# Scores of a batch in nine visits instead of ten, with the work beside them placed anew

### Which function is being tuned?

```python
q = feature_map(xn @ Wq)            # 16 heads; 1, x/2, x (x) x / (4 sqrt 2)
k = feature_map(xn @ Wk)
qk = tril(einsum('bhsd,bhtd->bhst', q, k))
out = einsum('bhst,bhtv->bhsv', qk, v) / (denom + EPS) @ Wo
# mixture of experts: 8 experts of 64, two for each token, and a shared one of 128
out += where(sel, mlp_e(xn) * wmean_e, 0);  out += mlp_shared(xn)
return x + attention + moe
```

### What does the change do?

From iteration 1 on a batch's scores come in nine sections: seven of two units and two of three. Units 16 and 19 are written to two of the `ps_x` tiles together, which are now one tensor, and not to `ps_s`. The gate and up products, projections, weighted sums and down products change sections, and the silus and copies of ScalarE with them. The mean weights of the experts, formed once in iteration 1, use another bank and come after the four low parts.

```diff
...
 CHUNKS = NC - 1
 W_PIECES = 4
 
-SECTIONS = SLOTS // 2
+FIRST_SECTIONS = tuple((u, u + 1) for u in range(0, SLOTS, 2))
+SECTIONS = FIRST_SECTIONS[:7] + ((14, 15, 16), (17, 18, 19))
+WIDE_UNITS = (16, 19)
 
 
 WQ, WK, WV = 0, H * F, 2 * H * F
...
 
         ps_s = ctx.enter_context(nc.psum_tensor("ps_s", [P, 2, 1024], fp32))
         ps_av = ctx.enter_context(nc.psum_tensor("ps_av", [P, S], fp32))
-        ps_x = [ctx.enter_context(nc.psum_tensor(f"ps_x{n}", [P, S], fp32)) for n in range(3)]
+        ps_three = ctx.enter_context(nc.psum_tensor("ps_x", [P, 3, S], fp32))
+        ps_x = [ps_three[:, n, :] for n in range(3)]
+        ps_pair = ps_three[:, 0:2, :].rearrange("p a s -> p (a s)")
 
         (B_VT, B_G0, B_U0, B_G1, B_V, B_U1, B_G2, B_U2, B_G3, B_U3, B_G4, B_U4,
          B_Q0, B_K0, B_Q1, B_K1, B_OUT) = (ps_x[n % 3] for n in range(1, 18))
...
 
         def batch_cols(b):
             return bass.ds(b * S, S) if not isinstance(b, int) else slice(b * S, b * S + S)
+
+        def unit_bank(b, u):
+
+            if isinstance(b, int) and b == 0:
+                return ps_s[:, u % 2, :]
+            return ps_pair if u in WIDE_UNITS else ps_s[:, (u - u // 17) % 2, :]
 
         def tile_bank(b, t):
 
...
                 act.wait_ge(scores_ready, b * SLOTS + u + 1)
                 if j == 0 and not (isinstance(b, int) and b == 0 and g < 2):
                     act.wait_ge(av_ready, b * NG + g - 1)
-                nc.scalar.activation(wts[:, g % 2, j, :], ps_s[:, u % 2, :], ACT.Square, bias=1.0,
+                nc.scalar.activation(wts[:, g % 2, j, :], unit_bank(b, u), ACT.Square, bias=1.0,
                                      scale=0.25).then_inc(squares_ready, 1)
 
             def sums_out_of_psum(b, g):
...
 
                 f, n = i - 1, i + 1
 
-                def squares():
+                def squares(*units):
                     if attend:
-                        square(i, 2 * k)
-                        square(i, 2 * k + 1)
-
+                        for u in units:
+                            square(i, u)
+
+                units = SECTIONS[k]
                 if k == 0:
-                    squares()
+                    squares(*units)
                     silu(f, 0)
                 elif k == 1:
-                    squares()
+                    squares(*units)
                     if attend:
                         sums_out_of_psum(f, 3)
                 elif k == 2:
-                    squares()
+                    squares(*units)
                     if isinstance(i, int) and i == 1:
                         act.wait_ge(selT_ps, 1)
                         nc.scalar.activation(selT[:].rearrange("p q n -> p (q n)"), ps_x[0][:],
...
                     if attend:
                         v_out(i)
                 elif k == 3:
-                    if attend:
-                        square(i, 2 * k)
-                    silu(f, 2)
-                    if attend:
-                        square(i, 2 * k + 1)
-                    silu(f, 3)
-                elif k == 4:
-                    squares()
+                    squares(*units)
                     if attend:
                         sums_out_of_psum(i, 0)
+                    silu(f, 2)
+                elif k == 4:
+                    squares(units[0])
+                    silu(f, 3)
+                    squares(units[1])
+                    silu(f, 4)
                 elif k == 5:
-                    squares()
-                    silu(f, 4)
+                    squares(*units)
                     if project:
                         qk_hi(n, 0)
                         qk_hi(n, 1)
+                        qk_hi(n, 2)
                 elif k == 6:
-                    squares()
+                    squares(*units)
+                    if project:
+                        qk_hi(n, 3)
                     if attend:
                         sums_out_of_psum(i, 1)
                 elif k == 7:
-                    squares()
-                    if project:
-                        qk_hi(n, 2)
-                        qk_hi(n, 3)
+                    squares(*units)
                 elif k == 8:
-                    squares()
-                elif k == 9:
-                    squares()
+                    squares(*units)
                     if attend:
                         sums_out_of_psum(i, 2)
 
...
                 first, final = (isinstance(i, int) and i == k for k in (0, NB))
                 if final:
                     sums_out_of_psum(i - 1, 3)
-                for k in range(SECTIONS):
+                for k, units in enumerate(FIRST_SECTIONS if first else SECTIONS):
                     if first:
-                        square(i, 2 * k)
-                        square(i, 2 * k + 1)
+                        for u in units:
+                            square(i, u)
                         beside_first(k)
                     else:
                         section_of(i, attend, experts, project, k)
...
 
             def mean_weights():
                 dve.wait_ge(wmean_ps, 1)
-                nc.vector.tensor_copy(wmean[:], ps_x[0][:, 0:2 * E].rearrange("p (a e) -> p a e", a=2)).then_inc(wmean_copied, 1)
+                nc.vector.tensor_copy(wmean[:], ps_x[2][:, 0:2 * E].rearrange("p (a e) -> p a e", a=2)).then_inc(wmean_copied, 1)
                 dve.wait_ge(wmean_copied, 1)
                 step(nc.vector.tensor_scalar(wmean[:, 1, :], wmean[:, 1, :], 1.0, None, ALU.max), route_step)
                 step(nc.vector.reciprocal(wmean[:, 1, :], wmean[:, 1, :]), route_step)
...
                 if project and experts:
                     qk_lo(n, 0)
                     qk_lo(n, 1)
+                    qk_lo(n, 2)
+                    qk_lo(n, 3)
                     if second:
                         mean_weights()
                         weigh_down()
-                    qk_lo(n, 2)
-                    qk_lo(n, 3)
                 if experts:
                     dve.wait_ge(num_in, f * 16 + 16)
                     dve.wait_ge(cum_ready, f + 1)
...
             def scores(b, u):
                 g, j = divmod(u, UNITS)
                 o = g // 2
-                if not (isinstance(b, int) and b == 0 and u < 2):
-                    pe.wait_ge(squares_ready, b * SLOTS + u - 1)
+                if isinstance(b, int) and b == 0:
+                    if u >= 2:
+                        pe.wait_ge(squares_ready, u - 1)
+                elif u < 2 and not (isinstance(b, int) and b == 1):
+                    pe.wait_ge(squares_ready, b * SLOTS + u - 2)
+                elif u == WIDE_UNITS[0]:
+                    if isinstance(b, int) and b == NB - 1:
+                        pe.wait_ge(hid_ready, (b - 1) * TILES + TILES)
+                    else:
+                        pe.wait_ge(qk_lo_ready, (b + 1) * 4 + 4)
+                else:
+                    pe.wait_ge(squares_ready, b * SLOTS + u - (1 if u < WIDE_UNITS[0] else 2))
                 if u % (2 * UNITS) == 0:
                     pe.wait_ge(stack_in[o], b * (16 * STACK_DMAS) + 16 * STACK_DMAS)
 
                 def pair(k, key, lo):
                     for a in range(2):
                         rows = slice(a * ROW_TILE, (a + 1) * ROW_TILE)
-                        last = nc.tensor.matmul(ps_s[:, u % 2, a * S + lo:a * S + lo + S - key * P],
+                        last = nc.tensor.matmul(unit_bank(b, u)[:, a * S + lo:a * S + lo + S - key * P],
                                                 k_st[rows, 2 * g + k, key * P:(key + 1) * P],
                                                 q_st[rows, 2 * g + k, key * P:S], start=True, stop=True)
                     return last
...
                     if t == 2:
                         if experts:
                             pe.wait_ge(hid_ready, f * TILES + 5)
-                            if second:
-                                pe.wait_ge(wmean_copied, 1)
                         else:
                             pe.wait_ge(xnT_ready, 4)
                     if t == 3:
...
                 def mean_weight_sums():
 
                     pe.wait_ge(per_e_ready, 1)
-                    pe.wait_ge(hid_ready, TILES)
-                    last = nc.tensor.matmul(ps_x[0][:, 0:2 * E], ones[:, 0:P], per_e[:].rearrange("p a e -> p (a e)"),
+                    pe.wait_ge(qk_lo_ready, 2 * 4 + 2)
+                    last = nc.tensor.matmul(ps_x[2][:, 0:2 * E], ones[:, 0:P], per_e[:].rearrange("p a e -> p (a e)"),
                                             start=True, stop=True)
                     last.then_inc(wmean_ps, 1)
 
...
                         if second:
                             pe.wait_ge(xnT_ready, NB)
                             pe.wait_ge(w_split, W_PIECES)
-                        elif not final:
-                            pe.wait_ge(qk_lo_ready, i * 4 + 4)
+                        else:
+                            pe.wait_ge(squares_ready, i * SLOTS)
```

(23 more changed lines are left out.)

### What did one profiled run look like?

The page is one execution under the profiler, slowest core; times in us unless marked ns, Lnnn a source line. Parts: engine busy times, 40 slices in busy tenths (PEclk is TensorE's granted clock), DMA queues, the critical chain, the costliest instruction groups (busy, mean ns, idle before and its releaser), DMA issues.

```text
span 616.9 us, 14606 instructions
## 1 busy us (share of the span) xinstructions
PE 588.4 (95%) x4828; PEld 387.9 (63%) x4828; DVE 301.8 (49%) x590; ACT 451.4 (73%) x593; POOL 220.6 (36%) x475
## 2 busy tenths in 40 slices
PE   9867888999999999999999999999999999999996
PEld 4434465666676667666676767667676767667665
DVE  7885867344443544344543544353543544352515
ACT  6688947786868787786868687786868687786841
POOL 2353423333333434333343333333333333333410
PEclk9888979999999999999999999999999999999999
DMA  3960325535264454545264455545263455545322
GB/s 117 337 220 3 120 63 176 154 105 210 59 202 120 141 172 157 154 117 195 70 205 113 139 172 155 155 127 187 70 212 101 148 162 155 155 142 175 82 53 61
DMA packets 68754, 87.29 MB, mean 141 GB/s; under 512 B 10688, under 2 KB 37568, under 8 KB 68160
## 3 DMA queue, kind: packets, MB, share of 16 engines
q1 hardware_dynamic: 68736, 87.06, 46.6%
HBM read 27.14 MB, written 9.57 MB: 59 GB/s over the span
## 4 chain that ended last, share of the span: by engine, by line
PE 82%; issue 6%; DVE 5%; ACT 5%; DMA 1%; SPq 0%; ACTq 0%; POOL 0%; DVEq 0%; POOLq 0%
PE ps_av L998 23%; PE ps_s L970 15%; PE ps_x L1012 12%; PE ps_x L950 10%; PE ps_x L952 7%; PE ps_x L951 7%; PE ps_x L1019 3%; PE ps_x L1032 2%; ACT wts L410 2%; PE ps_av L911 2%; ACT sil L427 1%; DMA xnT<-in_x 1%; PE ps_x L923 1%; DVE stat L608 1%; PE ps_x L938 0%
## 5 line engine op out<-in xcount | busy, mean ns | idle before, releaser
L410 ACT ACTIVATE wts<-ps_s 128x1024 f32<-128x1024 f32 x320 | 311.7, 1024 | 61.1 <-PE ps_s L970 59.0
L315 POOL TENSOR_SCALAR_AFFINE_SELECT wts<-wts 128x256 f32<-128x256 f32 x256 | 108.8, 449 | 167.5 <-ACT wts L410 167.5
L998 PE MATMUL ps_av<-wts,v_padded 128*32 128x512 f32 (+3 forms) x2048 | 152.4, 438 | 0.8 <-ACT raw_sums L417 0.8
L691 DVE TENSOR_TENSOR hid<-ps_x,sil 128x512 f32<-128x512 f32 x80 | 55.2, 690 | 158.6 <-PE ps_x L952 95.4
L970 PE MATMUL ps_s<-q_stack,k_stack 64*128 64x512 f32 (+3 forms) x1024 | 122.7, 346 | 4.7 <-ACT wts L410 2.6
L970 PEld LDWEIGHTS ps_s<-q_stack,k_stack 64*128 64x128 f32 x1024 | 78.8, 186 | 62.8 <-issue 35.0
L311 POOL TENSOR_SCALAR_AFFINE_SELECT wts<-wts 128x256 f32<-128x256 f32 x128 | 55.9, 436 | 154.0 <-ACT wts L410 153.4
L998 PEld LDWEIGHTS ps_av<-wts,v_padded 128*32 128x32 f32 x2048 | 58.0, 110 | 74.1 <-issue 65.7
L417 ACT ACTIVATE raw_sums<-ps_av 128x512 f32<-128x512 f32 x64 | 38.4, 600 | 60.6 <-PE ps_av L998 59.1
L1012 PE MATMUL ps_x<-wd,hid 128*128 128x128 f32 x640 | 78.2, 278 | 3.5 <-DVE hid L698 2.0
L950 PE MATMUL ps_x<-xa_hi,w_hi 128*128 128x512 f32 x176 | 78.2, 444 | 3.3 <-DVE cum L829 3.3
(11 more groups left out here) (143 smaller groups left out, 498.6 us busy)
## 6 DMA issues: line engine op xcount, KB each, us to landing
q_stack<-qk_parts SPq DMA_DIRECT2D x96, 256.0 KB, 2.4
k_stack<-qk_parts SPq DMA_DIRECT2D x96, 256.0 KB, 2.7
chosen<-choices SPq DMA_DIRECT2D x32, 256.0 KB, 4.1
sums<-raw_sums SPq DMA_DIRECT2D x64, 72.0 KB
xres<-in_x SPq DMA_DIRECT2D x16, 256.0 KB, 3.0
num<-sums SPq DMA_DIRECT2D x16, 256.0 KB, 3.3
rec<-recip SPq DMA_DIRECT2D x16, 256.0 KB, 3.3
out<-y SPq DMA_DIRECT2D x16, 256.0 KB, 2.3
```

What stands on the lines that cost most here:

```text
L315: nc.gpsimd.affine_select(out=v, in_=v, pattern=[[0, 2], [1, P]], **keep).then_inc(masked, 1)
L410: nc.scalar.activation(wts[:, g % 2, j, :], ps_s[:, u % 2, :], ACT.Square, bias=1.0, scale=0.25).then_inc(squares_ready, 1)
L691: nc.vector.tensor_tensor(hid[:, j, :], B_U[j][:], sil[:, j % 2, :], ALU.mult).then_inc(hid_ready, 1)
L998: last = nc.tensor.matmul(ps_av[32 * j:32 * j + VW, key * P:S], vp[:, key, g * GROUP + j, :], w, start=(n == 0), stop=(n == 3))
```

### How fast was the old version?

| | |
|---|---|
| median of three runs | 619.37 us (618.83 to 621.4) |
| the profiled execution's own time | 618.64 us, span 616.9 us |
| busy, share of the span | PE 95%, ACT 73%, PEld 63%, DVE 49%, POOL 36% |
| the chain that ended last | PE 82%, issue 6%, DVE 5%, ACT 5% |
| granted TensorE clock, mean | 0.983 |
| square of a unit (L410, ACT) | 320 of 1024 ns |
| copy of a projection (L433, ACT) | 60 of 611 ns |
| low part of a projection (L683, DVE) | 60 of 683 ns |
| silu (L427, ACT) / product with it (L691, DVE) | 80 of 607 ns / 80 of 690 ns |

### Did it help?

New time over old: 1.0196, so slower.

With the change the kernel takes 630.83 us (median of four runs, 629.17 to 633.94) against 619.14 us: a ratio of 1.0196, 95% interval 1.0152 to 1.0239. The profiled execution took 633.94 us, the longest of the four, with a span of 632.2 us; over the four runs the time rose as the mean granted clock fell, from 629.17 us at 0.981 to 633.94 at 0.973.

The account below looks back on a forecast made before the run. TensorE was taken to bound the kernel; minus 0.47 us an iteration, some 6.6 us over fourteen, less a third and about 1 us in the second iteration, left about 3.5 us: 615.8 us, range 610.5 to 620.5.

Parts of the forecast that it names:

- Nine visits for ten, minus 0.24 us: Steady iteration on TensorE: six units in two visits of three take 1.86 us, where three visits took 2.1.
- six entries into full-width products for five, plus 0.2: Steady iteration: the first product after a visit or weighted sums takes 0.43 us, not 0.23; one more such entry.
- the wait for the silu gone, minus 0.58: Steady iteration: the silu before the second projection moves one section earlier, so TensorE's 0.58 us wait on the chain goes.
- The sum, minus 0.47 us an iteration: Stated net of savings and new costs per iteration, some 6.6 us over fourteen, before taking off a third.
- The fourth projection waits 0.15 us: Steady iteration: the first projection's low part, after two squares, a copy and a subtraction, ends about 0.15 us after TensorE arrives.
- Unit 16 waits about 0.2 us for the last low part: Steady iteration: unit 16 waits behind three copies and two more squares, about 0.2 us more.
- The second iteration loses about 1 us: Second iteration: the mean weights lose the two projections that ran beside them, costing about 1 us.
- The iteration of batch 15 loses its wait for two squares and comes out even: Batch 15: the wait for two squares goes, but two of three visits have nothing between them; no net change.
- The way to the other side: Projection copies delay squares; fourth projection and unit 16 wait 1.0 us, not 0.35; iteration 0.2 us longer, 623 us; slower 0.17.

### Why was the prediction wrong?

I forecast 615.8 us, in a range of 610.5 to 620.5; the kernel took 630.83, 12 us more than before. Slower came out where faster had 0.55. The order of work that the change sets does save the time on TensorE itself that I had counted, but three of its new places in the lists each made another engine late. Iteration 1 lost most: 9.0 us between the scan that opens VectorE's part in its experts and the first output (32.9 us before, 41.9 after), by two places: a copy of ScalarE's that waits for a transfer now stands ahead of the silus, and the mean weights are formed later. Of the 9.0 us, 4.2 were idle time of TensorE and 4.8 the same 212 products taking longer (29.21 us busy before, 34.00 after), at a mean granted clock of 0.80 and not 0.90. The third, a wait of 0.68 us ahead of the fourth projection in every steady iteration, turned a gain of 0.36 us into a loss of 0.19 (34.57 us before, 34.76 after). With all three put right the kernel took 615.89 us, a ratio of 0.9961 to the kernel before.

- *Nine visits for ten, minus 0.24 us; six entries into full-width products for five, plus 0.2; the wait for the silu gone, minus 0.58.* Right. The visits took 6.59 us in all and 6.84 before, by the chain, with 0.66 for each that a wait hides. The third unit added 0.24 us in one visit and 0.29 in the other. The first product after a visit or after weighted sums took 0.43 or 0.44 us and not 0.23 where no wait came between; there are six such places in an iteration. The Trainium skill, TensorEngine Tiling (Array Packing), Key Properties, says that a change of tiling mode drains the engine. The trace agrees for the change to full width, with these 0.2 us; for the change from projections to the weighted sums it shows no cost, as these took their usual 2.29 us.
- *The sum, minus 0.47 us an iteration.* Its own terms do not give that: minus 0.24, minus 0.58, plus 0.2, plus 0.15 for the fourth projection and plus 0.2 for unit 16 make minus 0.27. The 0.2 of unit 16 was counted among the new waits but left out of the sum. As that wait did not come (below), the slip did no harm, and that is luck.
- *The fourth projection waits 0.15 us, as ScalarE takes two squares, a copy, and VectorE a subtraction.* This is the step that failed in the loop. The wait was 0.68 us in every steady iteration. I had followed ScalarE's list and taken VectorE to be ready with it. VectorE came 0.6 us later, because the denominators, the last product with a silu, its mask and the split of x stood ahead of the low part, and three of these took longer than in the trace of before: 0.66 us for 0.22, 0.63 for 0.42, 0.77 for 0.69. With GpSimd's masks cut to 4 columns of 128 they took 0.22, 0.43 and 0.69 us again, and the iteration 34.22 us: either a shorter list or quicker operations take most of the wait away. With the split of x moved behind the low parts alone, a steady iteration fell from 34.76 to 34.21 us and the kernel to 623.39 us, ratio 1.0076. Against 34.57 before the change that is a gain of 0.36 us, where I had forecast 0.47 before taking off a third; the wait that ScalarE's list left was 0.11 us, near my 0.15.
- *Unit 16 waits about 0.2 us for the last low part.* It did not wait: the last low part was done by 356.4 us, and unit 16 began right behind unit 15, at 357.65. ScalarE and VectorE had the 2.29 us of the weighted sums to catch up.
- *The second iteration loses about 1 us, as the mean weights lose the projections beside them.* This step failed by its size. The mechanism was right, but the slower products behind the wait were not in the forecast at all. The wait ahead of the down products rose from 1.52 us to 2.90, 1.4 us where I had counted 1. But the down products behind it then took 7.51 us, for 4.97 in two pieces before. From 110 to 120 us, where they ran, the granted clock was 0.66 on the mean, and so most of that stretch at 1.2 GHz and not 2.4; it was 1.00 in the same stretch before the change. Just before, TensorE had stood idle for those 2.90 us. With the mean weights formed earlier, and nothing else moved, the wait was 1.14 us, the products took 4.70 us at 1.00, the first output came 5.4 us sooner after the scan, and the kernel took 624.72 us, ratio 1.0118.
- *Nothing on ScalarE's copy of the first weighted sums.* The forecast has no term for it, and gives no reason. This step failed too. In the loop its new place cost nothing (0.78 us of idle ScalarE, off the chain). In iteration 1 the copy has to wait until the sums of batch 0 have been read by their transfers, which stand in the queue behind the choices of experts and end at 94.2 us. In the order before, two silus and two squares came ahead of it that now stand behind it, and ScalarE waited 1.50 us there. Now ScalarE was idle for 5.43 us, and TensorE for 2.73 behind it. With the copy alone moved behind the silus the first output came 3.8 us sooner after the scan, and the kernel took 628.28 us, ratio 1.0144.
- *The iteration of batch 15 loses its wait for two squares and comes out even.* It did not lose the wait: its chain shows 1.95 us of squares between two visits that follow each other (at 593.33 us), where before it showed 1.94 (at 584.12). From output to output it took 32.53 us and 31.85 before, a loss of 0.7 us.
- *The way to the other side.* I named late squares and a wait of 1.0 us, 623 us. A late engine was the right kind, but it was VectorE in the loop and not ScalarE, and the larger part lay in an iteration that runs once and to which I gave one sentence.

What stays open: how much of the 4.8 us of slower products belongs to which of the two waits of iteration 1. Each edit alone changed the waits and the clock together (down products of 7.51, 6.33 and 4.70 us). The last down products of the kernel stand behind a pause of 1.93 to 2.06 us in all eight kernels measured; they took 6.33 us in six of them and 4.70 in the other two, the one before the change and the one with the mean weights early. What decides between the two is not shown, so 1.6 of the 15.3 us between the two profiles have no known cause in the change.

### What carries over to other kernels?

When work moves between sections, follow the list of every engine up to the product that waits, not only that of the engine named in the wait, and add what a neighbour does to the durations there. Go through the first and the last iterations with their own waits (a transfer that starts late, a one-time step) as carefully as through the loop: what happens once can cost more than all turns of the loop (9.0 us here against 2.5). A change that loses 2% may hold a gain: here one copy, one split and one set of sums, none of them needed where they stood, lay between a ratio of 1.0196 and one of 0.9961.

### What did the runs show of the hardware?

Some of VectorE's operations from SBUF to SBUF took longer when a mask of GpSimd's ran beside them. The 128x64 sum of the denominators took 0.66 us when a mask began 0.22 us ahead of it, and ended at 349.99 us, the mask at 349.92; it took 0.22 us with GpSimd's masks cut to 4 columns of 128, and 0.22 to 0.24 in all sixteen iterations of the kernel before. The 128x512 copy of x took 0.63 us for 0.42, and its low part 0.77 for 0.69. Not all were touched: the product with the mask of the chosen experts, 128x512 and also from SBUF to SBUF, kept 0.68 us at 351.04 with a mask of GpSimd's beside it from 351.16. The reciprocal kept its 0.55 us beside the masks of the kernel before, and the products that read PSUM kept their 0.63 to 0.69 us. GpSimd paid too: the 128x512 mask took 670 ns in the mean before, 773 with the change and 879 with the copy and the split moved. The Trainium skill, GPSIMD Engine Reference, Specifications, says that GpSimd shares its SBUF interfaces with VectorE, and that it contends with instructions in a two-port mode or with two SBUF inputs. The trace agrees in part, with up to 0.44 us on one short operation with two inputs, and nothing on the product with the chosen experts, which has two as well.

Behind longer pauses of TensorE the granted clock was lower. In iteration 1 forty down products took 4.70 us at a granted clock of 1.00 behind pauses of 1.14 and 1.66 us; behind 2.57 and 2.89 us they took 6.33, behind 2.90 us 7.51, and behind 3.60 us 6.13 in one kernel and 7.61 in another. In the slow cases the mean clock was 0.60 to 0.76, between the two levels of 1.2 and 2.4 GHz; with the change it was 0.50, the lower level, from 112 to 116 us and 1.00 from 118 us on. The pause just before does not settle it alone: behind 1.93 to 2.06 us, at the end of the kernel, the same forty products took 4.70 us in two kernels and 6.33 in six.
